# The end of the attention stage woven around a first expert tile that is fixed by two of four groups

**Profile.** How to read it: one execution, slowest core, us unless ns; L and a number is a source line. 1 busy time by engine, 2 the same in 40 slices (tenths; PEclk the granted TensorE clock), 3 DMA queues, 4 the chain that set the end, 5 groups by cost and what they waited for, 6 DMA issues and landing times.

```text
span 509.0 us, 10590 instructions
## 1 busy us (share of the span) xinstructions
PE 466.8 (92%) x3649; PEld 400.2 (79%) x3649; DVE 311.1 (61%) x900; ACT 229.2 (45%) x858; POOL 143.7 (28%) x156
## 2 busy tenths in 40 slices
PE   5897999999999999999999799668897999999995
PEld 5576778878878878878877687557796999999994
DVE  4699886556887676887676976856663222222221
ACT  3355655455565555565554455323341322333231
POOL 3434631132523126523125223140223010111111
PEclk9799999999999999999999999979999999999998
DMA  8921886686100001000001000079927999999970
GB/s 245 291 73 66 254 260 218 198 290 197 34 2 1 1 1 44 1 2 1 2 0 44 1 1 3 2 232 338 376 69 247 381 374 368 340 330 316 331 265 19
DMA packets 62468, 79.13 MB, mean 155 GB/s; under 512 B 6154, under 2 KB 54733, under 8 KB 62416
## 3 DMA queue, kind: packets, MB, share of 16 engines
q1 hardware_dynamic: 60592, 74.19, 44.5%
q0 software_dynamic: 1728, 4.23, 2.2%
q10 hardware_dynamic: 96, 0.04, 0.0%
HBM read 55.99 MB, written 22.99 MB: 155 GB/s over the span
## 4 chain that ended last, share of the span: by engine, by line
PE 73%; DVE 20%; issue 4%; ACT 2%; POOL 1%; DVEq 0%; POOLq 0%
PE ps_acc L795 8%; PE ps_c L1009 7%; PE ps_a L728 7%; PE ps_acc L999 6%; PE ps_s L999 6%; PE ps_b L1009 6%; PE ps_b L738 6%; PE ps_c L826 5%; PE ps_d L714 4%; PE ps_s L773 4%; DVE rowmax L1623 2%; PE ps_b L813 2%; PE ps_c L813 2%; PE ps_s L766 2%; DVE probsT L1661 2%
## 5 line engine op out<-in xcount | busy, mean ns | idle before, releaser
L620 POOL TENSOR_TENSOR probs<-probs,recip 128x512 f32<-128x512 f32 x64 | 69.0, 1079 | 196.3 <-DVE recip L1646 196.3
L1116 ACT ACTIVATE probs<-ps_s,nmax 128x128 f32<-128x128 f32 x256 | 90.3, 365 | 74.3 <-DVE nmax L1632 74.3
L795 PE MATMUL ps_acc<-wout_split,oT 128*128 128x256 f32 x384 | 56.7, 300 | 9.8 <-DVE oT L1666 9.8
L795 PEld LDWEIGHTS ps_acc<-wout_split,oT 128*128 128x128 f32 x384 | 49.9, 198 | 14.3 <-DVE oT L1666 11.5
L1623 DVE TENSOR_REDUCE rowmax<-ps_s 128x4 f32<-128x512 f32 x64 | 44.0, 688 | 23.6 <-PE ps_s L773 21.5
L650 POOL DMA_INDIRECT out_dram<-y_sb,xs_sb x20 | 19.9, 994 | 125.3 <-DVE y_sb L1703 125.3
L728 PE MATMUL ps_a<-x_split,wq_split 128*128 128x512 f32 x192 | 53.4, 414 | 1.1 <-DVE x_split L1271 1.1
L1116 ACT ACTIVATION_READ_ACCUMULATOR probs<-ps_s,nmax 128x1 f32 x256 | 52.3, 204 | 0.0
L1208 ACT ACTIVATE hT<-ps_acc,b_cur 128x128 f32<-128x128 f32 x80 | 22.8, 368 | 51.6 <-PE ps_acc L999 42.5
L714 PE MATMUL ps_d<-ctx_split,wk_split 128*128 128x512 f32 x160 | 42.0, 393 | 2.2 <-DVE wk_split L1302 2.2
L826 PEld LDWEIGHTS ps_c<-probsT,v_sb 128*64 128x64 f32 x512 | 28.1, 139 | 19.4 <-DVE probsT L1661 10.1
(11 more groups left out here) (225 smaller groups left out, 773.7 us busy)
## 6 DMA issues: line engine op xcount, KB each, us to landing
w_sb<-in_L_ffn_W_dram SPq DMA_DIRECT2D x40, 1024.0 KB, 8.5
rows_list<-filling SPq DMA_DIRECT2D x8, 2210.0 KB, 8.5
xs_sb<-rows_list SPq DMA_DIRECT2D x21, 130.0 KB, 4.8
b_sb<-in_L_ffn_b_dram SPq DMA_DIRECT2D x20, 128.0 KB, 9.3
x_sb<-in_x_dram SPq DMA_DIRECT2D x4, 512.0 KB, 6.8
ctx_sb<-in_ctx_dram SPq DMA_DIRECT2D x4, 384.0 KB, 4.0
wq_raw<-in_L_xattn_Wq_dram SPq DMA_DIRECT2D x2, 512.0 KB, 6.4
wout_raw<-in_L_xattn_Wout_dram SPq DMA_DIRECT2D x1, 1024.0 KB, 10.9
```

Source lines behind the costliest of these rows:

```text
L620: pool.tensor_tensor(part, part, over(recip[:, half, :], 2, P), ALU.mult).then_inc(probs_ready, 1)
L795: ins = pe.matmul(ps_acc[:, b * D:(b + 1) * D], oT[:, o, b * P:(b + 1) * P], wout_split[:, w, hp, :], start=(hp == 0 and b % 2 == 0 and i ...
L1116: ins = act.activation(probs[n % 2][:, half * GT + b, :], ps_s[:, half * GP + b * P:half * GP + (b + 1) * P], ACT.Exp, bias=nmax[:, half, ...
```

**Old kernel.**

| what | value |
|---|---|
| time, median of 3 runs (lowest to highest) | 511.73 us (510.12 to 512.04) |
| the profiled execution's own time | 510.8 us |
| its span in the profile | 509.0 us |
| TensorE busy | 466.8 us, 92% |
| DVE, ACT, POOL busy | 311.1, 229.2, 143.7 us |
| chain that ended last | TensorE 73%, DVE 20%, issue 4%, ACT 2%, POOL 1% |

**Reference program.**

```python
# x (16,128,256), ctx (16,128,192); 16 heads of 64; 8 experts, F = 1024
def attention(x, ctx):                       # x: layer-normed
    x = layer_norm(x, g_norm)
    q, (k, v) = x @ Wq, split(ctx @ Wkv)
    k, v = [null_k, k], [null_v, v]          # one null key and value in front, per head
    out = softmax(q k^T * 64**-0.5) @ v      # fp32, masked
    return layer_norm(out @ Wout, g_out)

def moe(h):                                  # h: (2048, 256), layer-normed
    p = softmax(h @ Wr); e = argmax(p)       # one expert for each row
    return max(p) * (gelu(h @ W1[e] + b1[e]) @ W2[e] + b2[e])

x = x + tanh(g_xattn) * attention(layernorm(x), ctx)
out = x + tanh(g_ffn) * moe(layernorm(x))
```

**Patch.** The first expert tile is chosen from two groups only (`first_tile`, unit 28), as the first expert with at least 128 rows; its weights go into the memory of the value weights, free by then, and its rows are asked for at once. Its row transpose comes at the end of unit 30, its hidden product in unit 31 where no projection is left, and its outputs in two halves around the last output additions. The tables of tiles 1 to 4 are made in and after unit 31, with fewer operations; for them the order of requests is first weights of tile 1, rows of tiles 1 to 3, then the other weights. The routing of the third group runs one unit later at its end. After the attention the router's parts are spread otherwise between the tiles; positions are scanned with a running row, which drops three operations.

In the first units the product of the null key with the query weights goes from DVE to GpSimd, as does half of a split of the value weights; the statistics of the later groups move to units 1, 4 and 7; the null output is made in 32-column pieces and summed by one more product; three more filler products stand ahead of the first projections.

```diff
         FIRST_SIDE = (0, 1, 2, 3, NULL_SCORES, None, NULL_OUT, None)
         SIDE = (0, 1, 2, 3, NULL_SCORES, TURN_H2, LOGITS, COUNTS)
-        LAST_SIDE = (None, None, None, TURN_H2, LOGITS, COUNTS, None, None)
+        LAST_SIDE = (None, None, None, None, TURN_H2, LOGITS, COUNTS, None)
...
+        def turn_bank(n, half):
+            return ps_s[:, half * GP:(half + 1) * GP] if n == UNITS - 1 else (ps_b, ps_c)[half][:, :]
+
+        def hidden_chunk(i, j, f):
+            if isinstance(i, int) and i == j == 0:
+                return (ps_a, ps_d)[f // 4][:, f % 4 * P:(f % 4 + 1) * P]
+            return ps_h[j % 2][:, f * P:(f + 1) * P]
...
+            sp.wait_ge(first_ready, 1)
+            sp.wait_ge(proj_v, len(V_UNITS))
+            weights(0, 0, reused=False)
+            sp.wait_ge(listed, 16 * GT * (NG - 2))
+            rows(0, 0, reused=False)
             sp.wait_ge(early_ready, 1)
-            sp.wait_ge(proj_v, len(V_UNITS))
             sp.wait_ge(proj_k, UNITS)
-            for j in range(NB):
+            e = expert_of(0, 1)
+            first_weights(e, 0, 1, reused=False)
+            sp.wait_ge(early_ready, 2)
+            sp.wait_ge(listed, 16 * GT * (NG - 1))
+            for j in range(1, NB):
+                rows(0, j, reused=False)
+            second_weights(e, 0, 1, reused=False)
+            for j in range(2, NB):
                 weights(0, j, reused=False)
-                if j == 0:
-                    sp.wait_ge(early_ready, 2)
-                    sp.wait_ge(listed, 16 * GT * (NG - 1))
-                rows(0, j, reused=False)
+            rows(1, 0)
             weights(1, 0)
-            rows(1, 0)
...
+            make(pool.tensor_tensor(nk_prod, wq_raw.rearrange("p k (h d) -> p (k h) d", h=H),
+                                    over(nk_row[:, :], 1, KD * H), ALU.mult))
...
+                if n == 0:
+                    low_parts(wv_raw, wv_split, wv_high, wv_low)
...
-                if last and hp == 6:
-                    list_rows(NG - 2)
...
+            list_rows(NG - 2)
             power(rstd_a, avar_ready, apow_done, NG)
             send(0, 0)
...
-                if n > 0:
+                if 0 < n < UNITS - 1:
                     pe.wait_ge(oT_low_ready, n)
...
+            keep_busy(x_columns, 2)
             pe.wait_ge(wk_low, 2)
             project_k(0)
+            keep_busy(x_columns, 1)
...
+                if n + 1 == UNITS:
+                    hidden(0, 0)
                 if n >= 1:
                     weigh(n - 1)
...
+                if n == UNITS - 2:
+                    pe.wait_ge(k_ready, UNITS)
+                    turn_rows(0, 0)
...
+
+            turn_probs(UNITS - 1)
             add_out(UNITS - 2)
-            turn_probs(UNITS - 1)
             weigh(UNITS - 1)
             turn_null(NG - 1)
-            turn_rows(0, 0)
+            outputs(0, 0, 0, FC // 2)
             add_out(UNITS - 1)
             add_null(NG - 1)
...
-            tile(0, 0)
+            outputs(0, 0, FC // 2, FC)
+            turn_next(0, 0)
             pe.wait_ge(acc_free, NG)
             hidden(0, 1)
             turn_next(0, 1)
             outputs(0, 1)
+            hidden(0, 2)
+            turn_next(0, 2)
+            outputs(0, 2, 0, FC // 2)
             pe.wait_ge(h2_ready, NG)
             turn_h2(ps_a, 0).then_inc(side_ps, 1)
             turn_h2(ps_d, 1).then_inc(h2_turned, 1)
+            outputs(0, 2, FC // 2, FC)
...
+            hidden(0, 3, 0, 2)
             turn_tall(ps_a, talls_before(UNITS) + 1).then_inc(side_ps, 1)
-            hidden(0, 2)
+            hidden(0, 3, 2, FC)
+            turn_next(0, 3)
             pe.wait_ge(side_free, LATE_TASKS + 2)
             pe.wait_ge(onehot_ready, NG)
             router_counts().then_inc(side_ps, 1)
-            turn_next(0, 2)
-            outputs(0, 2)
-            tile(0, 3)
+            outputs(0, 3)
...
             def null_weights():
-                dve.wait_ge(nk_in, 16)
-                dve.wait_ge(wq_in[1], 16)
-                link(dve.tensor_tensor(nk_prod, wq_raw.rearrange("p k (h d) -> p (k h) d", h=H),
-                                       over(nk_row[:, :], 1, KD * H), ALU.mult))
+                dve.wait_ge(pool_made, PRODUCT_MADE)
...
+            def first_tile():
+
+                link(dve.tensor_tensor(fill_f[:, :], next_row, region[:, :], ALU.subtract))
+                link(dve.scalar_tensor_tensor(out=fill_f[:, :], in0=fill_f[:, :], scalar=float(P), in1=iota_e8[:, :],
+                                              op0=ALU.is_ge, op1=ALU.mult))
+                link(dve.tensor_reduce(first_full[:, :], fill_f[:, :], AX_X, ALU.min))
+                link(dve.tensor_scalar(eid_i[:, 0:1], first_full[:, :], float(E), None, ALU.add))
+                link(dve.tensor_scalar(row_i[:, 0:1], first_full[:, :], float(E), float(CAP), ALU.add, ALU.mult))
+                link(dve.tensor_scalar(has[:, 0, :], iota_e8[:, :], first_full[:, 0:1], None, ALU.is_equal))
+                dve.sem_inc(first_ready, 1)
...
                 if g == NG - 1:
                     if hp == 2:
-                        router(g - 1, 0)
+                        router(g - 1, 1)
                     if hp == 3:
-                        router(g - 1, 3)
-                    if hp == 5:
+                        router(g - 1, 2)
+                    if hp == 4:
+                        router(g - 1, 4)
+                    if hp == 6:
                         router(g - 1, 6)
-                    if hp == 6:
+                    if hp == 7:
                         router(g - 1, 7)
...
+                    if hp == 4:
+                        first_tile()
+                    if hp == 5:
+                        take_b1(0, 0)
                     if hp == 6:
-                        early_experts()
+                        norm_rows(0, 0)
...
+                if n == UNITS - 1:
+                    early_experts()
                 if n >= 1:
                     oT_low(n - 1)
...
                 if n == UNITS - 2:
-                    early_rows()
+                    take_rows(0, 0)
             take_probs(UNITS - 1)
+            early_rows()
             oT_low(UNITS - 1)
```

More of the change, by code:

```diff
@@ L54, in flamingo_layer @@
     SCALE = DH ** -0.5
+    ROWS_EACH = P // GT
     FC = F // P
@@ L128, in flamingo_layer @@
         region = sb("region", [P, E])
[L129 to L133, removed]
+        keep_scan = sb("keep_scan", [P, E, 1 + GT])
+        ranks = sb("ranks", [P, GT, E])
+        runs = sb("runs", [P, E, 1 + GT])
+        upto = sb("upto", [P, E, 1 + GT])
+        next_row = upto[:, :, GT]
         pos_f = sb("pos_f", [P, GT])
@@ L361, in talls_before @@
         def talls_before(n):
-            return (n > 1) + sum(side_of(m) in (NULL_SCORES, LOGITS) for m in range(n))
+            return (n > 1) + sum(side_of(m) in TALL for m in range(n))
         def turns_h2(n):
@@ L383, in flamingo_layer, with rows_bank @@
         V_BANKS = {(0, 0, 1): ps_c, (0, 0, 2): first_banks[2], (0, 0, 3): first_banks[3], (0, 1, 1): first_banks[2]}
+        def turn_bank(n, half):
[4 more added lines that the diff above has]
+            return ps_h[j % 2][:, f * P:(f + 1) * P]
+        def rows_bank(i, j):
+            return ps_d[:, 0:D] if isinstance(i, int) and i == j == 0 else ps_x[j % 2]
+        null_bank = (ps_d[:, 0:P], ps_d[:, 0:P], ps_d[:, 0:P], ps_s[:, 0:P])
         def v_bank(u):
@@ L583, in _ @@
             make(pool.memset(ones_e[:, :], 1.0))
-            make(pool.memset(taken[:, :], 0.0))
+            make(pool.memset(same_row[:, :], 0.0))
+            rows = same_row[:, :].rearrange("p (b r) -> p b r", b=GT)
+            for b in range(GT):
+                make(pool.affine_select(out=rows, in_=rows, compare_op=ALU.not_equal, fill=1.0, base=-b * ROWS_EACH,
+                                        pattern=[[0, GT], [-1, ROWS_EACH]], channel_multiplier=1))
             make(pool.memset(keep_scan[:, :, :], 1.0))
@@ L626, in _ @@
                     power(rstd_a, avar_ready, apow_done, g)
-                if last and hp == 3:
+                if last and hp == 4:
                     power(rstd_h, hvar_ready, hpow_done, g)
@@ L752, in null_scores, with null_out @@
                 return ins
+            def null_out():
+                pe.wait_ge(nvd_ready, 1)
+                for c in range(HP):
+                    ins = pe.matmul(ps_a[c % GT * ROWS_EACH:(c % GT + 1) * ROWS_EACH, 0:D], nv_diag[:, c, :],
+                                    wout_raw[:, c, :], start=(c < GT), stop=(c >= GT), skip_group_check=True)
+                return ins
             def turn_tall(bank, count):
                 pe.wait_ge(tall_ready, count)
-                return pe.transpose(bank[:, P:2 * P], tall[:, :], ident[:, :])
+                return pe.transpose(bank[:, P:2 * P], tall[:, 0:P], ident[:, :])
             def score(n):
@@ L807, in turn_probs @@
                     pe.wait_ge(v_by_act, v_counts(units[0])[0])
```

(143 more changed lines are left out.)

139 lines of the change are left out of this document (48 added, 91 removed).

**Outcome.** Faster: a run takes 3.1% less time than it did.

The changed kernel takes 495.24 us (median of 4 runs, 494.95 to 496.22) against 511.04 us (median of 4 runs) of the kernel before on the same chip: a ratio of 0.9694, 95% interval 0.9668 to 0.972, or 15.8 us less. The profiled execution took 494.95 us, its span 493.2 us.

What follows compares the result with a forecast made beforehand. TensorE was taken as busy nearly throughout, idling for DVE around the end of attention. From 511.7 us, 11 us there and 1.5 us at the start were subtracted, giving about 499 us, range 492.5 to 506.

Steps and rivals of the forecast that it cites:

- the start: First units: DVE drops a 2.29 us product from the chain, GpSimd takes it up, the sum still waits; 1.5 us won.
- the end of attention: Last two attention units and first expert tiles: of some 14 us of TensorE waits and slow running, 11 us won.
- The mechanism: End of attention: table work leaves unit 30, first tile's products fill TensorE's waits, its weights come early; idle time is won.
- the allowance of 3 us for the waits that stay: Tile 1's rows still need the third group listed, the last tables still need the last group; 3 us left for both.
- The forecast's way to a slower end: Units 28 to 31: DVE steps delay softmaxes, late listing idles TensorE 12.5 us plus 2 us; near 514 us, chance 0.06.
- the later tiles run back to back: Later expert tiles: they follow each other on TensorE without gaps, so the gain should last to the end.

Runs made afterwards that it cites:

- the one with nine fillers: The changed kernel with nine filler products, their result unused, on TensorE in its wait ahead of tile 5; 496.29 us.

**Why the prediction was right in total and wrong in its parts.**

499 us (492.5 to 506) was forecast and 495.24 us measured, a gain of 15.8 us for one of 12.5. Two terms of the sum were mis-sized, in opposite directions: the start was priced at 1.5 us and gave 8.6, the end of attention was priced at 11 us and gave 3.3. A further 3.9 us in between were not in the sum. That the total came out near the forecast is luck.

**The main cause lies in the first units, and was priced at 1.5 us.** The forecast saw one DVE product of 2.29 us leave the chain at the start. In fact TensorE reaches the score of pair 8 (of 32 pairs of heads, one for each unit) at 97.41 us instead of 106.00, 8.6 us earlier.

The largest single piece of the 15.8 us, 5.2 us, is won in units 0 to 5, where TensorE had stood waiting for DVE: with DVE's work there partly moved to GpSimd and put in another order, these waits are gone. In unit 1, before and after:

```profile
39.97 1.43 PE L738 MATMUL ps_b<-wv_split,ctx_split 128*128 128x512 f32 x5 [1.12 <-DVE wv_split L1302]
43.31 1.08 PE L747 MATMUL ps_d<-x_split,wqn_twice 128*32 128x128 f32 x32 [1.91 <-DVE kT L1277]
```

```profile
36.93 1.43 PE L774 MATMUL ps_b<-wv_split,ctx_split 128*128 128x512 f32 x5
38.28 1.08 PE L783 MATMUL ps_d<-x_split,wqn_twice 128*32 128x128 f32 x32
```

With the DVE work of the first units put back at its old places both waits came back and the kernel took 502.07 us, 6.8 us more; 1.6 us of these are a slow clock behind the waits, which the kernel before did not have. With only the null product and the half split of the value weights back on DVE it took 497.56 us and lost 2.6 us by pair 8. About as much again is thus the new order, by difference: the keys of pair 1 are copied at 25.10 us and no longer at 31.30 us behind the null weights, and the statistics of three groups no longer stand in three units in a row.

Two more gains at the start were not priced at all. In unit 6 the null output, made in 32-column pieces, takes TensorE 1.07 and 0.59 us instead of 3.61, and the unit is 2.0 us shorter; this is read from the traces, and no run put it back. The three filler products give 1.3 us ahead of the first score: without them the granted clock was 0.50 of full speed when the first queries were projected, with them 1.00, and the kernel lost 1.6 us by pair 8. The step that failed was to price the one operation that leaves the engine, and not the waits of TensorE that the whole order of DVE's first units made.

The Trainium skill, "GPSIMD Engine Reference", section "Engine selection", sends elementwise work to VectorE, with GpSimd about twice as slow for two inputs. The trace agrees on the speed (4.93 against 2.28 us); the move won all the same, since DVE was what TensorE waited for and GpSimd was not.

**A part of the gain was not in the sum: 3.9 us between pairs 8 and 31.** It comes in steps of about 1 us in units 12, 16, 20 and 24 (4.0 us together), where routing steps moved. One of them, TensorE at pair 16, before and after, in order of time:

```profile
189.20 1.09 PE L826 MATMUL ps_c<-probsT,v_sb 128*64 128x128 f32 x16 [1.01 <-DVE probsT L1661]
```

```profile
179.09 1.09 PE L871 MATMUL ps_c<-probsT,v_sb 128*64 128x128 f32 x16
```

Before, the router's last part ran on DVE ahead of the probabilities' copies, and TensorE waited 1.01 us for them; now it runs behind them, shorter by three operations. This is read from the two traces; no run put these steps back.

**The end of attention was priced at 11 us and gave 3.3** (4.2 if counted from the score of pair 30). The mechanism was right: the first tile's products run where TensorE stood still, its weights come early, the waits for probabilities vanish and the last additions run at full speed. With the tile computed late the stretch from the last score to the end grew by 1.7 us, and with its weights asked for late as well by 4.3 us (500.43 us in all). What failed is the allowance of 3 us for the waits that stay: from the last score on TensorE's waits came to 13.8 us before and still to 9.0 us after. The first matmul of tile 1 comes 20.9 us earlier than before (336.56 against 357.48 us), so 8.4 us had been won behind the last score; 5.1 us were then given back. The chain of waits of the changed kernel shows to what:

```profile
362.60 0.96 POOL rows_list L648
...
366.40 4.29 DMA rows_list<-stage,pos_i
...
371.56 2.15 DMA xs_sb<-rows_list
...
374.20 0.50 PE ps_c L965 x2
...
375.29 6.68 PE ps_acc L982 x32
```

Once tiles 0 to 4 run sooner, the listing of the last group is what tile 5 waits for: four scattered stores issued by GpSimd one after the other, 4.29 us until the last has landed, then the rows' own transfer. TensorE stands still for 4.45 us, and its next product takes 6.68 instead of 3.73 us, with a granted clock of 0.50 from 375 to 378 us. With five filler products in that wait the product took 3.83 us and the kernel 494.07 us: the slow clock was the cause of the slow product, and 1.2 us of its 2.9 us are to be had. Most of the rest is taken back, since tile 5 then starts 0.4 us later and the two tiles behind it reach their rows before these have landed (0.35 and 0.49 us of new waits).

The forecast's way to a slower end was a late listing that keeps the rows of tile 1 back. It is real, but small there: waits of 0.88 and 1.35 us ahead of a product that then took 5.44 us, and nothing like the 12.5 us that it named. The larger price fell to tile 5. The forecast's claim that the later tiles run back to back held: behind the product of tile 5 the trace shows no further wait of TensorE.

**What to carry to other kernels.**

Where one engine waits for another, price the whole order of the other engine's work by the waits that it makes, unit by unit; marks at the same instruction of each round show at once where time is won and where it is given back, which a list of waits over one stretch does not. When work is pulled forward, look for the next thing on the same path that does not move with it (here the listing of the last group): most of what is won behind it comes back as a wait there. And count a wait of TensorE with the slow matmuls that follow it.

**What the runs showed of the hardware.**

The same wait did not always end at the same clock. In unit 26 TensorE waited 1.91 us in the changed kernel and in the one with nine fillers, which do not differ up to there. In the first the products behind the wait ran in 1.70 and 0.60 us at a granted clock of 1.00; in the second in 2.13 and 1.05 us, at a mean of 0.58 from 270 to 272 us, and the unit lasted 1.6 us longer. Waits of 1.12 and 1.91 us in unit 1 kept the clock at 1.00 in the kernel before, and waits of 1.11 and 1.93 us with the first units put back were followed by 0.50. No run shows what decides it. The hidden product of tile 1 was slow (5.44 us) behind waits of 0.88 and 1.35 us with one short transpose between them. The Trainium skill, "TensorE: Matmul & The Clock Gate", section "What's actually happening", has two levels, 1.2 GHz after idleness and 2.4 GHz when busy; the granted clock of 0.50 and 1.00 in these profiles agrees.
